# Steps 1 to 5 of a fused GNN and mixture-of-experts kernel, with counts, checks and TensorE's work in another order

## The edit

In steps 0 to 5:

- VectorE compares the edge numbers (`count_after`) in step 0 instead of step 3, and TensorE sums them in steps 1 and 2 instead of step 4, in bank 4 instead of bank 3.
- `row0` is worked out in step 3 (`row_starts`), without the factor that made it zero where a tile is crowded; a minimum with a table made by GpSimd bounds it instead. The crowding check (`count_check`) is at the end of VectorE's step 5, and each engine reads the flag after its loops instead of before them.
- TensorE's step 5 has T3 and T2 ahead of the first window's edge sums; one `pick_deg` moves from step 3 to step 4.
- VectorE makes the one-hot of window 6 at the end of step 4 instead of in step 5; degree reads, the low parts of W1, the gate's index, `low2`, `low3` and `add_sums` change places.
- GpSimd gathers row block 5 ahead of the low part of block 2, and block 6 in step 5 instead of step 4; ScalarE's `gate_exp` in step 4 comes after `norm_x`.

The loop from step 6 on is the same. The core of the diff:

```diff
-GATHER_AT = {3: 5, 4: 6}
+GATHER_AT = {3: 5, 5: 6}
...
-        def steps(eng, body, first, last, ahead=1, staged=(0, 0), after_known=None):
+        def steps(eng, body, first, last, ahead=1, staged=(0, 0), after_loops=None):
 
             start, stop = first // RING, first // RING + (T - ahead - first) // RING
             for s in range(first):
                 body(Tile(None, s), ALL)
-            if after_known is not None:
-                after_known()
             full, part = max(staged[0], start), max(staged[0] + staged[1], start)
...
+            if after_loops is not None:
+                after_loops()
             for s in range(stop * RING, last):
                 body(Tile(None, s), NONE)
...
# GpSimd
+            nc.gpsimd.iota(row_bound[:], [[P, TP]], base=-FIRST * P, channel_multiplier=0).then_inc(s_bound, 1)
...
+                if s.c in GATHER_AT:
+                    gather(Rows(None, GATHER_AT[s.c]))
                 if s.c in LOW_AT:
                     edge_low(Rows(None, LOW_AT[s.c]))
-                if s.c in GATHER_AT:
-                    gather(Rows(None, GATHER_AT[s.c]))
...
# ScalarE
-                if s.c >= S_GATE:
+                if s.c == 5:
                     gate_exp(s.back(S_GATE))
                 if s.c > 0:
                     norm_x(s.back(-1))
+                if s.c == 4:
+                    gate_exp(s.back(S_GATE))
...
# TensorE
-            def count_edges():
+            def count_edges(some):
 
                 pe.wait_ge(s_cnt, 1)
-                for g in range(K // J4):
+                for g in some:
                     for j in range(0, J4, 2):
-                        last = mm(bank[3][0:1, COUNTS], ones_b[:], after[:, g, :, j:j + 2], start=(g == j == 0),
+                        last = mm(bank[4][0:1, COUNTS], ones_b[:], after[:, g, :, j:j + 2], start=(g == j == 0),
                                   stop=(g == K // J4 - 1 and j == J4 - 2))
                 last.then_inc(s_cnt_sum, 1)
...
                 elif s.c == 5:
                     pe.wait_ge(s_dread, 4)
                     F1mm(s.back(4))
+                    pe.wait_ge(s_dread, 5)
+                    T3(s.back(S_T3))
+                    T2(s.back(3))
                 edge_sums(s.back(-1))
-                if s.c == 3:
+                if s.c == 1:
+                    count_edges(range(2))
+                elif s.c == 2:
+                    count_edges(range(2, K // J4))
+                elif s.c == 3:
                     pe.wait_ge(s_dread, 2)
                     pick_deg(3)
+                elif s.c == 4:
+                    pe.wait_ge(s_rows, 1)
                     pick_deg(4)
-                elif s.c == 4:
-                    count_edges()
-                elif s.c == S_T3:
-                    pe.wait_ge(s_rows, 1)
-                    pe.wait_ge(s_dread, 5)
-                    T3(s.back(S_T3))
-                if s.c >= 3:
+                if s.c in (3, 4):
                     T2(s.back(3))
...
# VectorE
+            def row_starts():
+                dve.wait_ge(s_cnt_sum, 2)
+                done(v.tensor_reduce(after_all[:], bank[4][0:1, COUNTS].rearrange("p (t j) -> p t j", j=2), AX_X, ALU.add))
+                done(v.tensor_scalar(per_tile[:], after_all[:], after_all[:, 0:1], -2.0, ALU.subtract, ALU.mult))
+                dve.wait_ge(s_bound, 1)
+                v.tensor_tensor(row0[:], per_tile[:], row_bound[0:1, :], ALU.min).then_inc(s_rows, 1)
...
             done(v.reciprocal(dis0[:], deg_root[:]))
+            deg_of_rows(0, FIRST, J4)
             low1(Tile(None, 0))
...
                 if s.c > 0:
                     low1(s)
-                if s.c == 4:
-                    deg_of_rows(2)
                 if s.c >= S_GATE:
                     gate_top(g)
-                if s.c == 5:
-                    window_onehot(Tile(None, OWN))
-                if prepared:
+                    dve.wait_ge(s_top, g.number(1))
+                    gate_index(g)
+                    gate_same(g)
+                if prepared and s.c != 5:
                     edge_stats(prepared)
                     edge_mean_var(prepared, s)
                 if s.c >= S_STATS:
                     stats_x1(s.back(S_STATS))
+                if s.c == 4:
+                    low2(s.back(3))
+                    add_sums(s.back(-1))
+                elif s.c == 5:
+                    low3(s.back(S_T3))
+                    deg_of_rows(4)
+                    edge_stats(prepared)
+                    edge_mean_var(prepared, s)
                 stats_x(s.back(-2))
                 if s.c >= S_STATS:
                     mean_var(1, s.back(S_STATS))
                 dve.wait_ge(s_st[0], s.number(3))
                 mean_var(0, s.back(-2))
-                if s.c >= S_GATE:
-                    dve.wait_ge(s_top, g.number(1))
-                    gate_index(g)
-                    gate_same(g)
-                if s.c == 5:
-                    deg_of_rows(4)
-                    low3(s.back(S_T3))
-                if s.c in (3, 4):
-                    add_sums(s.back(-1))
-                    low2(s.back(3))
-                elif s.c == 5:
-                    low2(s.back(3))
-                    add_sums(s.back(-1))
-                elif s.c > 0:
+                if 0 < s.c < 4:
                     add_sums(s.back(-1))
                 if s.c == 0:
-                    deg_of_rows(0, FIRST, J4)
+                    count_after()
+                    deg_of_rows(1)
                 elif s.c == 1:
                     own_onehots(range(2, 3))
-                    low_w1(range(2))
+                    low_w1(range(3))
                 elif s.c == 2:
-                    deg_of_rows(1)
+                    low_w1(range(3, DC))
                 elif s.c == 3:
-                    low_w1(range(2, DC))
-                    count_after()
+                    row_starts()
+                    low2(s.back(3))
+                    deg_of_rows(2)
                 elif s.c == 4:
-                    counts()
+                    window_onehot(Tile(None, OWN))
                     hidden(g)
                     deg_of_rows(3)
                 else:
+                    low2(s.back(3))
+                    add_sums(s.back(-1))
                     hidden(g)
                     window_onehot(s.back(-2))
+                    count_check()
```

More of the change, by code:

```diff
@@ L159, in build @@
         per_tile = sb("per_tile", [1, TP])
+        row_bound = sb("row_bound", [P, TP], I32)
         per_max = sb("per_max", [1, 1])
@@ L162, in build @@
         worst = sb("worst", [1, 1])
-        fits = sb("fits", [1, 1])
         crowded = sb("crowded", [1, 1], I32)
@@ L234, in build @@
         s_fn = sem("first_norms"); s_scaled = sem("edge_scale_ready"); s_cnt = sem("counts_ready"); s_cnt_sum = sem("counts_summed")
-        s_rows = sem("row_starts_ready")
+        s_rows = sem("row_starts_ready"); s_flag = sem("crowded_ready"); s_bound = sem("row_bound_made")
         s_g = [sem(f"rows_gathered{i}") for i in range(3)]
@@ L469, in load_flag @@
             def load_flag():
+                sp.wait_ge(s_flag, 1)
                 flags.append(sp.value_load(crowded[0:1, 0:1], min_val=0, max_val=1))
-            steps(sp, step, 2 * RING, T + STORE_LAG, staged=(6, 1), after_known=load_flag)
+            steps(sp, step, 2 * RING, T + STORE_LAG, staged=(6, 1), after_loops=load_flag)
             def general(at, n):
@@ L695, in load_flag @@
             def load_flag():
-                pool.wait_ge(s_rows, 1)
+                pool.wait_ge(s_flag, 1)
                 flags.append(pool.value_load(crowded[0:1, 0:1], min_val=0, max_val=1))
-            steps(pool, step, RING, T + S_GATE, ahead=2, staged=(6, 0), after_known=load_flag)
+            steps(pool, step, RING, T + S_GATE, ahead=2, staged=(6, 0), after_loops=load_flag)
             def general(at, n):
@@ L948, in load_flag @@
             def load_flag():
-                act.wait_ge(s_rows, 1)
+                act.wait_ge(s_flag, 1)
                 flags.append(act.value_load(crowded[0:1, 0:1], min_val=0, max_val=1))
-            steps(act, step, RING, T + S_T3, staged=(6, 0), after_known=load_flag)
+            steps(act, step, RING, T + S_T3, staged=(6, 0), after_loops=load_flag)
             def general(at, n):
@@ L1177, in early_step @@
                     F1mm(s.back(4))
+                    pe.wait_ge(s_dread, 5)
+                    T3(s.back(S_T3))
+                    T2(s.back(3))
                 edge_sums(s.back(-1))
-                if s.c == 3:
+                if s.c == 1:
[3 more added lines that the diff above has]
+                elif s.c == 3:
                     pe.wait_ge(s_dread, 2)
                     pick_deg(3)
+                elif s.c == 4:
+                    pe.wait_ge(s_rows, 1)
                     pick_deg(4)
-                elif s.c == 4:
-                    count_edges()
-                elif s.c == S_T3:
-                    pe.wait_ge(s_rows, 1)
```

(23 more changed lines are left out.)

## The computation

```python
# _L0_gnn_ref, on layernorm(x)
deg = jax.ops.segment_sum(jnp.ones(row.shape[0], dtype=x.dtype), row, num_segments=n)
dis = jax.lax.rsqrt(deg)
norm = dis[row] * dis[col]
h = x @ W.T + b
out = jax.ops.segment_sum(norm[:, None] * h[row], col, num_segments=n)
return jax.nn.relu(out)
...
# _L0_ffn_ref, on layernorm(x + the above)
gate_logits = jnp.einsum('sbd,de->sbe', x, Wg) + bg
weights, selected = jax.lax.top_k(gate_logits, K)
weights = jax.nn.softmax(weights.astype(jnp.float32), axis=-1)
onehot = jax.nn.one_hot(selected, E, dtype=weights.dtype)
comb = jnp.einsum('sbk,sbke->sbe', weights, onehot)
h = jax.nn.relu(jnp.einsum('sbd,edf->sbef', x, W1) + b1)
y = jnp.einsum('sbef,efd->sbed', h, W2) + b2
out = jnp.einsum('sbe,sbed->sbd', comb, y)
```

## Where the time went without the edit

| what | before |
|---|---|
| median time | 658.2 us |
| the profiled execution: its own time, and its span | 659.27 us, 657.4 us |
| granted TensorE clock, mean | 0.995 |
| TensorE busy | 627.8 us (96%) |
| VectorE busy | 517.8 us (79%) |
| GpSimd busy | 410.3 us (62%) |
| ScalarE busy | 356.6 us (54%) |
| chain that ended last, share on TensorE | 91% |

### One profiled run, no edit

How to read it: one execution, slowest core, us unless ns; L and a number is a source line. 1 busy time by engine, 2 the same in 40 slices (tenths; PEclk the granted TensorE clock), 3 DMA queues, 4 the chain that set the end, 5 groups by cost and what they waited for, 6 DMA issues and landing times.

```text
span 657.4 us, 14644 instructions
## 1 busy us (share of the span) xinstructions
PE 627.8 (96%) x3659; PEld 545.1 (83%) x3659; DVE 517.8 (79%) x1640; ACT 356.6 (54%) x738; POOL 410.3 (62%) x1056
## 2 busy tenths in 40 slices
PE   3899699999999999999999999999999999999996
PEld 2767588888888888888888888888888888888884
DVE  7889788788888878888777887778777778877764
ACT  5766356666555556655455545555455555545531
POOL 1578477777777777777565555555555555555551
PEclk9999799999999999999999999999999999999999
DMA  6431645544555444445433333333433334331011
GB/s 168 161 114 49 214 140 162 159 146 144 151 171 169 149 144 144 144 169 168 128 97 96 114 113 110 96 96 108 115 109 99 96 99 116 114 103 50 33 48 51
DMA packets 45866, 79.87 MB, mean 122 GB/s; under 512 B 11190, under 2 KB 11319, under 8 KB 45842
## 3 DMA queue, kind: packets, MB, share of 16 engines
q1 hardware_dynamic: 44082, 73.85, 35.6%
q0 software_dynamic: 1760, 5.77, 3.9%
HBM read 48.29 MB, written 31.31 MB: 121 GB/s over the span
## 4 chain that ended last, share of the span: by engine, by line
PE 91%; DVE 4%; DMA 2%; ACT 2%; issue 1%; SPq 0%; ACTq 0%; DVEq 0%
PE bank L1083 72%; PE bank L1121 5%; PE bank L1077 5%; PE bank L1068 3%; PE bank L1138 2%; DMA cst<-constants_dram 1%; PE bank L1139 1%; DVE st L1324 1%; DMA win<-edge_rows 0%; ACT both L757 0%; ACT w_nat L763 0%; DVE both L1305 0%; DVE hL L1483 0%; DVE split L1473 0%; PE bank L980 0%
## 5 line engine op out<-in xcount | busy, mean ns | idle before, releaser
L1083 PE MATMUL bank<-wH,split 128*128 128x512 f32 x624 | 209.2, 396 | 1.1 <-DVE split L1473 1.1
L1083 PE MATMUL bank<-w1H,split 128*128 128x296 f32 x632 | 143.0, 300 | 0.0
L1083 PEld LDWEIGHTS bank<-wH,split 128*128 128x128 f32 x624 | 117.5, 188 | 26.8 <-ACT split L828 1.9
L856 ACT ACTIVATE w_nat<-both,shift,scale 128x512 f32<-128x512 f32 x79 | 64.5, 816 | 117.3 <-POOL shift L547 117.3
L1083 PE MATMUL bank<-wL,split 128*128 128x512 f32 x312 | 123.5, 396 | 0.0
L849 ACT ACTIVATE both<-bank,dis 128x512 f32<-128x512 f32 x79 | 54.4, 688 | 109.2 <-PE bank L1083 109.2
L1083 PEld LDWEIGHTS bank<-w1H,split 128*128 128x128 f32 x632 | 107.0, 189 | 3.7
L653 POOL TENSOR_TENSOR both<-both,xr 128x512 f32<-128x512 f32 x79 | 101.4, 1283 | 2.1 <-ACT both L849 0.6
L598 POOL TENSOR_TENSOR pick<-same,gw 128x16 f32<-128x16 f32 x79 | 17.1, 216 | 127.4 <-DVE same L1507 127.3
L1493 DVE COPY lg<-bank 128x8 f32<-128x8 f32 x79 | 13.1, 166 | 104.5 <-PE bank L1083 104.5
L1083 PE MATMUL bank<-w1L,split 128*128 128x296 f32 x316 | 88.8, 300 | 0.0
(11 more groups left out here) (209 smaller groups left out, 1334.4 us busy)
## 6 DMA issues: line engine op xcount, KB each, us to landing
xr<-in_x_dram SPq DMA_DIRECT2D x78, 256.0 KB, 2.8
out_dram<-both SPq DMA_DIRECT2D x78, 256.0 KB, 2.1
win<-edge_rows SPq DMA_DIRECT2D x73, 258.0 KB, 2.8
edge_rows<-staged SPq DMA_DIRECT2D x18, 516.0 KB, 2.7
w_nat<-in_L_gnn_W_dram SPq DMA_DIRECT2D x1, 1024.0 KB, 8.1
edge_rows<-first_rows SPq DMA_DIRECT2D x2, 512.0 KB, 6.3
w_nat<-in_L_ffn_W_dram SPq DMA_DIRECT2D x4, 128.0 KB
w_nat<-in_L_ffn_W_dram SPq DMA_DIRECT2D x1, 512.0 KB, 3.8
```

The source lines that it names most:

```text
L856: nc.scalar.activation(z1[:, q, :], x1[:, t.c % RING, :], ACT.Identity, bias=shift[:, 1, q:q + 1], scale=scale[:, 1, q:q + 1]).then_inc(s_ ...
L1083: last = mm(out, l, r, start=(i == 0), stop=(i == len(groups) - 1))
```

## On the chip

Run time went down by 0.61%.

The changed kernel took 656.12 us (median of 14 runs, 653.29 to 657.68) where the kernel before, timed beside it, took 659.79 us (14 runs, 657.8 to 661.41). The ratio is 0.9939, with a 95% interval of 0.9927 to 0.9951: 4.0 us faster, 3.2 to 4.8 us by the interval (the two medians are 3.7 us apart).

A forecast was written before the change was run, and what follows sets the result against it. TensorE, gapless from 78.26 us, was taken as the bound, so only an earlier step 6 helps: T1(6) near 76.4 to 77 us gains 1.3 to 1.9 us, giving 656.5 us, range 653.4 to 658.8 us.

The forecast's parts named there:

- The sum: Startup chain from row 2 staged near 61.4 us to T1(6) at 76.4 to 77 us, against 78.26 us before.
- the startup gain: Before step 6: 1.3 to 1.9 us gained out of 6.1 us of TensorE standstill.
- the store of staged row block 2: Ahead of window 6: row 2 staged near 61.4 us, stored near 64.4 us, window there near 67.4 us.
- the forecast's strongest way to a loss: Gather and store share queues: window 6 after 69 us, low2(2) after 78 us, kernel about 660 us; slower 0.11.
- the W of tile 1: VectorE's step 0: a 0.9 us comparison and 1.0 us degree read ahead of low1(1) delay W(1) about 1.35 us.
- The second F1: Behind F2, ahead of step 6: it waits for low2(2), near 75.2 us; T1(6) follows near 76.4 to 77 us.
- The low clock: Startup, around F2: part of the low clock, 0.53 in the stretch from 70 to 73 us, stays.

The follow-up runs named there:

- the changed kernel's second trace: The changed kernel timed again, unchanged, against the kernel before: 655.60 us (5 runs), ratio 0.9959.
- the third trace of the new order: The changed kernel's instructions with the SBUF layout of the kernel before: 659.37 us (10 runs), ratio 1.0009; the traced execution took 657.79 us.

## Review

### Why the prediction was right in its number and wrong in its reason

The prediction was 656.5 us, faster, in a range of 653.4 to 658.8 us. The measured 656.12 us lies in it and the direction is right. That is luck: it forecast 1.7 us off 658.2 us, all of it from an earlier start of step 6, and the measured gain, 4.0 us by the ratio of 0.9939 (659.79 to 656.12 us by the medians), came from somewhere else.

**The main cause.** A new table in SBUF moved `split`, the tensor that holds the weights of W and F1, 24 of the 43 matmuls of a step, by 288 bytes, from 32 bytes past a multiple of 64 to a multiple of 64. A step of the loop then takes 7.508 us instead of 7.557 us, which over 72 steps is 3.5 us. Moving this tensor alone by 32 bytes in the kernel before gave 656.32 against 658.89 us (ratio 0.9951, 0.9933 to 0.9970). Moving everything else as the change does, and leaving this tensor 32 bytes past a multiple of 64, gave 659.60 us (1.0005, 0.9991 to 1.0019).

**The step that failed.** The prediction said that from 78.26 us on, where step 6 and with it the loop begin, TensorE runs without a gap, and that only an earlier start of step 6 shortens the kernel. The first half is nearly true (90 to 91% of the chain is TensorE's); the second isn't. Without a gap the time is the number of matmuls times their spacing, and here the spacing was not fixed by shape and clock: the same 12 matmuls of W took 2.80 or 2.76 us at a granted clock of 1.00, by where `split` lay. Step 6 started at 78.63 us instead of 78.26 us in the two first traces, and the kernel was faster all the same. The sum has no term for the tensor that the diff adds and the one that it drops.

**The size of the startup gain.** The prediction forecast the first T1 of step 6 at 76.4 to 77 us; with the new order it came at 78.63, 78.07 and 76.87 us in three traces, the last of them from the fastest of ten executions. With the old addresses the whole new order took 659.37 against 658.72 us (ratio 1.0009, 0.9995 to 1.0022), at best 0.3 us less, so the 1.3 to 1.9 us that the prediction gave to the order are outside the interval. Point by point, in the changed kernel's first trace where no other is named:

- That the store of staged row block 2 would become what the window waits for, and that VectorE would wait for the window in step 4 ahead of the work TensorE needs, was right. `row0` was 7.6 us earlier, the window only 0.8 us, and VectorE stood 3.36 us for it. The window landed at 67.25 us, against a forecast of 67.4 us. It came out so close because two errors met: row 2 was staged at 59.9 us and not 61.4 us, and the store took 4.47 us and not 3.0 us. In the other two traces of the new order it took 2.84 and 2.70 us, and 2.7 us in the kernel before. So the forecast's strongest way to a loss, that the gather now ahead of the store holds it up, isn't borne out: the gather is ahead in all three, and two of the stores took no longer for it. Why one took 4.47 us stays open.
- That the W of tile 1 would start about 1.35 us later was too much: 43.19 us against 42.53 us, 0.66 us later.
- T3 was forecast at 68.5 us, 1.1 us behind the window; it began at 69.32 us, 2.1 us behind it, since VectorE's one-hot, the hidden layer and the degree read that T3 waits for took that long.
- A wait on ScalarE, which is not in the forecast's steps, lies between T3 and F2. ScalarE runs in order, and its gate exponential of step 5 stands ahead of the high part of T3's result, and needs VectorE's `top`, which itself was queued behind the window. T3's matmuls began at 69.32 us, but the high part was only begun at 71.69 us: `top` came at 70.68 us, the exponential at 70.79 us, and the norm of x for tile 6 at 70.99 us. Behind that, VectorE's low part of T3's result (`low3`) ended at 72.73 us, but F2 also waits for a degree read that the new order puts behind `low3`; it ended at 73.14 us. F2 started at 73.34 us instead of the forecast 72.5 us, 0.2 us later than before. The second F1 did not wait for `low2`, as was forecast (75.2 us): `low2` ended at 75.85 us, and F2 only at 76.47 us.
- The low clock stayed, and cost more than the forecast had for it. F2 took 3.13 us (73.34 to 76.47 us) as before the change, and F1 behind it 2.16 us (76.47 to 78.63 us) where the next takes 1.62 us; the forecast left F1 1.2 to 1.8 us, at its lower end less than F1 takes at a granted clock of 1.00. Granted clock: 0.63 from 70 to 73 us and 0.67 from 73 to 80 us, between the levels of 1.2 and 2.4 GHz; it was 1.00 from 65 to 70 us and fell after TensorE had stood 3.5 us ahead of T3. In the changed kernel's second trace the standstills were shorter, 3.0 and 1.8 us, but the granted clock was 0.50 from 70 to 73 us, F1 took 2.89 us, and step 6 began only 0.2 us earlier than before. In the third trace of the new order, with standstills of 1.7 and 2.8 us, the clock was 0.83 in both stretches, and step 6 began at 76.87 us. The Trainium skill, "TensorE: Matmul & The Clock Gate", in the section "What's actually happening", says that the array's clock is throttled by default and that activity releases it; the trace agrees in that the clock is 1.00 from 40 to 65 us, where TensorE is busy for 23.2 of 25 us, falls behind the first standstill, and is 1.00 again from 80 to 90 us, where TensorE is busy throughout.

**What stays open.** The runs show that 32 bytes of `split` decide it, and that the matmuls that load weights from it are the ones that speed up. They don't show whether the cost is in reading the weights at such an address or in how those reads meet the writes of ScalarE and VectorE into the same tensor; the records of the weight loads from `split` are equal before and after (188 ns each), and so are the writers' own times (691 and 692 ns for VectorE's low part in `split`, 565 and 566 ns for ScalarE's high part). Nor was 64 told apart from larger powers of two: the two fast places, 156,352 and 156,608, are both 64 past a multiple of 128, the two slow ones 32 and 96 past one. Nor is it known why F2, whose `hH` was 32 past a multiple of 64 in the changed kernel, was no slower for it. And the first pair's 4.0 us are 0.5 us more than the loop gives, which is within its interval.

### What to carry to other kernels

Where one engine has no gaps, look at the start-to-start spacing of its instructions in the loop in both traces before looking for waits: 3 to 4 ns on each of 12 matmuls and about 1 ns on 12 more, in 72 steps, was worth more here than a rearranged startup. A diff that adds or drops a tensor moves all behind it; list the start addresses of both kernels, and compare them modulo 64 for operands of the busiest instructions. To credit a reordering, time it with the old addresses. And one pair of traces can't size a startup: the kernel before began step 6 at 78.26 us in one trace and at 78.95 us in the other.

### What the runs showed of the hardware

The start address of a stationary operand (what TensorE loads as weights) can cost time: with `split` 32 bytes past a multiple of 64, W's 12 matmuls (128x512, fp32r) took 2.80 us a step, and at a multiple of 64 2.75 to 2.76 us; F1's 12 (128x296) 1.64 and 1.62 to 1.63 us, all at a granted clock of 1.00. The Trainium skill, "SBUF — State Buffer", "Operand start alignment", asks for starts at a multiple of the element size, here 4 bytes, and says that this is about legality, not speed. Both places meet it, and the runs agree that both are legal, while the faster one saves 3.5 us of 657 us. It is not so for every stationary operand here: `hH` went from a multiple of 64 to 32 past one, and F2 stayed at 1.62 to 1.64 us. Nor did the neighbours of `split` matter: with `xg` to `z` at multiples of 64 instead of 32 past one, and `split` left 32 past, the kernel took 659.60 against 658.89 us.

The low clock can take back what a shorter standstill gives. In the changed kernel's second trace against the first of the kernel before, with 4.8 us of standstill instead of 6.1 us, F2 and F1 behind it took 6.01 us instead of 5.12 us, at a granted clock of 0.50 instead of 0.53 from 70 to 73 us and 0.65 instead of 0.71 from 73 to 80 us.
